# Causal attention: scores reduced in units of up to 1024 columns, held in two slots of two PSUM banks

### What is the reference?

```python
qkv = x @ in_proj_w.T + in_proj_b
q, k, v = jnp.split(qkv, 3, axis=-1)
...
scores = jnp.einsum('bqhd,bkhd->bhqk', q, k) * d ** (-0.5)
scores = jnp.where(_mask(s)[None, None], -jnp.inf, scores)   # masks j > i
attn = jax.nn.softmax(scores, axis=-1)
ctx = jnp.einsum('bhqk,bkhd->bqhd', attn, v).reshape(b, s, e)
return ctx @ out_proj_w.T + out_proj_b
```

### What does the change do?

The score units become one query tile by at most 1024 keys (24 per head instead of 40) in two slots of two banks each, banks 0 to 3. PE computes such a unit in one or two pieces of at most 512 columns; the first piece waits until the unit two before it is reduced, and the last one signals DVE. DVE reduces both banks with one instruction. `mpart` holds two partial maxima for each query tile instead of four, and an elementwise maximum joins them. The ring of the transposed products and of the turned maximum shrinks from four banks (3 to 6) to three (4 to 6). In a round, transposed products 0 to 2 of the next round are issued in turn with the score pieces, and the fourth one after the values.

```diff
--- before.py
+++ after.py
@@ -1333,7 +1333,7 @@
         self.vh = sb("vh", [P, 2, TILES, self.MV])
         self.qs = sb("qs", [P, self.NBUF, SEQ], BF16)
         self.ks = sb("ks", [P, self.NBUF, SEQ], BF16)
-        self.mpart = sb("mpart", [P, 2, TILES, 4])
+        self.mpart = sb("mpart", [P, 2, 2, TILES])
         self.loaded, self.zeroed = g.sem("ca_loaded"), g.sem("ca_zeroed")
 
     def load(self, sp):
@@ -1374,8 +1374,8 @@
     place = {i: (q, s) for q in range(NG) for s, i in enumerate(tiles_of[q])}
     pos = {i: q * CH + s * P for i, (q, s) in place.items()}
 
-    s_units = [(i, quarter, min((i + 1) * P, (quarter + 1) * CH) - quarter * CH)
-               for i in range(JT) for quarter in range(4) if (i + 1) * P > quarter * CH]
+    s_units = [(i, hf, min((i + 1) * P, (hf + 1) * 2 * CH) - hf * 2 * CH)
+               for i in range(JT) for hf in range(2) if (i + 1) * P > hf * 2 * CH]
     NSU = len(s_units)
 
     def valid(j, q):
@@ -1385,7 +1385,7 @@
     NTU = sum(len(r) for r in rounds)
     before_round = [sum(len(r) for r in rounds[:j]) for j in range(JT + 1)]
 
-    weight = [cols // P for i, quarter, cols in s_units]
+    weight = [cols // P for i, hf, cols in s_units]
     PER_HEAD = sum(weight)
     done_by = []
     n_done, w_done = 0, 0
@@ -1540,7 +1540,7 @@
                     if q == rounds[j][0]:
                         wait(act, pv_mm, r - 1)
                     n = valid(j, q) * P
-                    nc.scalar.activation(pt[:, r % 2, q, 0:n], ps[:, 3 + slot_after["unit", r, q] % 4, 0:n], ACT.Exp
+                    nc.scalar.activation(pt[:, r % 2, q, 0:n], ps[:, 4 + slot_after["unit", r, q] % 3, 0:n], ACT.Exp
                                          ).then_inc(exp_done, 1)
                     k += 1
 
@@ -1569,26 +1569,30 @@
                                           start=False, stop=(k == 1), skip_group_check=True)
                 return mm
 
-            def score(u):
+            def score(u, c0):
 
                 head, n = divmod(u, NSU)
-                i, quarter, cols = s_units[n]
+                i, hf, cols = s_units[n]
                 b = head % NBUF
+                slot = 2 * (u % 2)
                 if n == 0:
                     pe.wait_ge(heads_in[b], 192 * (head // NBUF + 1))
-                wait(pe, max_done, u - 2)
-                diag = quarter * CH + cols == (i + 1) * P
-                mm = nc.tensor.matmul(ps[:, u % 3, 0:cols], qs[0:HALF, b, pos[i]:pos[i] + P],
-                                      ks[0:HALF, b, quarter * CH:quarter * CH + cols],
+                if c0 == 0:
+                    wait(pe, max_done, u - 1)
+                w = min(CH, cols - c0)
+                diag = hf * 2 * CH + c0 + w == (i + 1) * P
+                mm = nc.tensor.matmul(ps[:, slot + c0 // CH, 0:w], qs[0:HALF, b, pos[i]:pos[i] + P],
+                                      ks[0:HALF, b, hf * 2 * CH + c0:hf * 2 * CH + c0 + w],
                                       start=True, stop=not diag, skip_group_check=True)
                 if diag:
-                    mm = masked(ps[:, u % 3, cols - P:cols], 0)
-                mm.then_inc(s_mm, 1)
+                    mm = masked(ps[:, slot + c0 // CH, w - P:w], 0)
+                if c0 + w == cols:
+                    mm.then_inc(s_mm, 1)
 
             def ring_free(at):
 
-                if at >= 4:
-                    kind, n = t_ring[at - 4]
+                if at >= 3:
+                    kind, n = t_ring[at - 3]
                     if kind == "turn":
                         pe.wait_ge(m_split, 4 * n + 1)
                     else:
@@ -1598,7 +1602,7 @@
                 at = slot_after["turn", head]
                 pe.wait_ge(mx_done, head + 1)
                 ring_free(at)
-                nc.tensor.transpose(ps[0:JT, 3 + at % 4, 0:P], mx[:, :], g.ident[:, :]).then_inc(mT_mm, 1)
+                nc.tensor.transpose(ps[0:JT, 4 + at % 3, 0:P], mx[:, :], g.ident[:, :]).then_inc(mT_mm, 1)
 
             def turned(r, q):
                 if r >= BH * JT:
@@ -1613,11 +1617,11 @@
                 if j == 0 and q == rounds[j][0]:
                     pe.wait_ge(m_in, 48 * (h + 1))
                 diag = place[j][0] == q
-                mm = nc.tensor.matmul(ps[:, 3 + at % 4, 0:n], ks[HALF:P, b, j * P:j * P + P],
+                mm = nc.tensor.matmul(ps[:, 4 + at % 3, 0:n], ks[HALF:P, b, j * P:j * P + P],
                                       qs[HALF:P, b, q * CH:q * CH + n],
                                       start=True, stop=not diag, skip_group_check=True)
                 if diag:
-                    mm = masked(ps[:, 3 + at % 4, n - P:n], HALF)
+                    mm = masked(ps[:, 4 + at % 3, n - P:n], HALF)
                 mm.then_inc(t_mm, 1)
 
             def values(r):
@@ -1632,8 +1636,12 @@
                                           start=(j == 0), stop=(j == JT - 1 - q), skip_group_check=True)
                 mm.then_inc(pv_mm, 1)
 
-            for u in scores_in(-1):
-                score(u)
+            def pieces(r):
+
+                return [(u, c0) for u in scores_in(r) for c0 in range(0, s_units[u % NSU][2], CH)]
+
+            for u, c0 in pieces(-1):
+                score(u, c0)
             for h in turned_in(0):
                 turn_max(h)
             for q in range(NG):
@@ -1641,13 +1649,14 @@
             for r in range(BH * JT):
                 for h in (turned_in(r) if r > 0 else ()):
                     turn_max(h)
-                todo = scores_in(r)
-                for n in range(max(NG, len(todo))):
+                todo = pieces(r)
+                for n in range(max(3, len(todo))):
                     if n < len(todo):
-                        score(todo[n])
-                    if n < NG:
+                        score(*todo[n])
+                    if n < 3:
                         turned(r + 1, n)
                 values(r)
+                turned(r + 1, 3)
 
             pe.wait_ge(inv_done, 1)
             for b in range(4):
@@ -1699,23 +1708,26 @@
 
             def reduce(u):
                 head, n = divmod(u, NSU)
-                i, quarter, cols = s_units[n]
+                i, hf, cols = s_units[n]
                 col_ = place[i][0] * 4 + place[i][1]
+                slot = 2 * (u % 2)
                 dve.wait_ge(s_mm, u + 1)
                 if n == 0:
                     wait(dve, mx_done, head - 1)
-                v.tensor_reduce(mpart[:, head % 2, col_, quarter:quarter + 1], ps[:, u % 3, 0:cols], AX.X, ALU.max
+                v.tensor_reduce(mpart[:, head % 2, hf, col_:col_ + 1],
+                                ps[:, slot:slot + 2, :].rearrange("p a b -> p (a b)")[:, 0:cols], AX.X, ALU.max
                                 ).then_inc(max_done, 1)
                 if n == NSU - 1:
                     dve.wait_ge(max_done, NSU * (head + 1))
                     wait(dve, mT_mm, head)
-                    v.tensor_reduce(mx[:, :], mpart[:, head % 2, :, :], AX.X, ALU.max).then_inc(mx_done, 1)
+                    v.tensor_tensor(mx[:, :], mpart[:, head % 2, 0, :], mpart[:, head % 2, 1, :], ALU.max
+                                    ).then_inc(mx_done, 1)
 
             def split_max(head):
                 dve.wait_ge(mT_mm, head + 1)
                 wait(dve, m_in, 48 * head)
                 ms = 4 * head
-                bank = 3 + slot_after["turn", head] % 4
+                bank = 4 + slot_after["turn", head] % 3
                 v.tensor_scalar(nm[:, :], ps[0:JT, bank, 0:P], -1.0, None, ALU.mult).then_inc(m_split, 1)
                 dve.wait_ge(m_split, ms + 1)
                 v.tensor_copy(mrow[:, 0, :], nm[:, :]).then_inc(m_split, 1)
```

### What does the profiler show before the change?

One profiled execution on the slowest core, in us unless ns is written; L12 is line 12 of the kernel. 1 busy time (PEld: TensorE's weight loads), 2 busy tenths in 40 slices (PEclk: granted clock), 3 DMA queues, 4 the chain that ended last, 5 costly groups with the idle time before them and its releaser, 6 DMA issues. The chain is left out here.

```text
span 4306.5 us, 104413 instructions
## 1 busy us (share of the span) xinstructions
PE 3888.8 (90%) x42696; PEld 2746.9 (64%) x42696; DVE 3575.5 (83%) x4657; ACT 3122.8 (73%) x4047; POOL 2112.8 (49%) x1197
## 2 busy tenths in 40 slices
PE   6899999999999999966888879999999999999997
PEld 4577777777777777752333357777777777777775
DVE  4788888888888888847888568888888888888884
ACT  1677777777777787732777657777777777887774
POOL 1555565555555555530000055555566555555552
PEclk8899999999999999986999989999999999999998
DMA  2111111111111111101111021111111111111110
GB/s 83 56 39 33 55 35 31 58 33 49 44 33 54 39 34 35 32 15 53 33 34 34 12 96 43 30 53 39 34 59 33 49 44 33 54 39 34 34 33 20
DMA packets 96178, 177.76 MB, mean 41 GB/s; under 512 B 19708, under 2 KB 62200, under 8 KB 93944
## 3 DMA queue, kind: packets, MB, share of 16 engines
q1 hardware_dynamic: 93784, 172.53, 13.3%
q10 hardware_dynamic: 2080, 0.79, 0.1%
HBM read 54.38 MB, written 4.26 MB: 14 GB/s over the span
## 5 line engine op out<-in xcount | busy, mean ns | idle before, releaser
L1025 POOL TENSOR_TENSOR f_rot<-f_rot 128x1024 f32<-128x1024 f32 x192 | 452.8, 2358 | 488.4 <-DVE f_rot L838 488.4
L1038 POOL TENSOR_TENSOR f_kn<-f_rot,f_ny 128x1024 f32<-128x1024 f32 x192 | 367.3, 1913 | 620.7 <-DVE f_ny L913 620.7
L833 DVE TENSOR_TENSOR f_rot<-f_ps,f_tab 128x1024 f32<-128x1024 f32 x384 | 464.7, 1210 | 189.1 <-PE f_ps L474 147.2
L1033 POOL TENSOR_TENSOR f_rot<-f_rot 128x1024 f32<-128x1024 f32 x192 | 454.6, 2368 | 137.3 <-DVE f_rot L838 137.2
L1029 POOL TENSOR_TENSOR f_prob<-f_prob,f_sinv 128x1024 f32<-128x1024 f32 x192 | 365.5, 1904 | 212.0 <-DVE f_sinv L876 212.0
L1543 ACT ACTIVATE ca_pt<-ca_ps 128x256 f32<-128x256 f32 (+3 forms) x928 | 326.9, 426 | 196.5 <-PE ca_ps L1568 124.7
L838 DVE TENSOR_TENSOR f_rot<-f_ps,f_tab 128x1024 f32<-128x1024 f32 x384 | 466.2, 1214 | 0.0
L743 ACT ACTIVATE f_aT<-f_ps 64x1024 f32<-64x1024 f32 x384 | 390.9, 1018 | 95.6 <-PE f_ps L565 88.5
L736 ACT ACTIVATE f_sq<-f_ps 128x1024 f32<-128x1024 f32 x192 | 196.8, 1025 | 360.9 <-DVE f_rot L838 360.9
L508 PE MATMUL f_ps<-f_w_qkv,f_xst 128*128 128x512 f32 x768 | 370.9, 605 | 76.3 <-DVE f_hT L865 76.3
L717 ACT ACTIVATE f_qT<-f_ps 64x1024 f32<-64x1024 f32 x384 | 389.2, 1014 | 69.0 <-PE f_ps L482 66.7
(11 more groups left out here) (175 smaller groups left out, 8378.0 us busy)
## 6 DMA issues: line engine op xcount, KB each, us to landing
f_vB<-f_vA SPq DMA_DIRECT2D x192, 384.0 KB, 3.6
f_vB<-f_vA SPq DMA_DIRECT2D x192, 128.0 KB, 3.4
f_w_qkv<-in_Wqkv SPq DMA_DIRECT2D x12, 1536.0 KB, 8.4
f_xst<-za SPq DMA_DIRECT2D x192, 64.0 KB, 1.8
f_w_o<-in_Wo SPq DMA_DIRECT2D x12, 512.0 KB, 5.2
f_w<-in_W SPq DMA_DIRECT2D x12, 341.0 KB
f_rope<-in_rope SPq DMA_DIRECT2D x2, 1536.0 KB, 13.5
parts_scratch<-ca_part SPq DMA_DIRECT2D x6, 512.0 KB, 2.6
```

What stands on the lines that cost most here:

```text
L833: nc.vector.tensor_tensor(rot1[:, x, :].rearrange("p (h d) -> p h d", d=DH), src, cos.to_broadcast([P, HEADS, DH]), ALU.mult)
L1025: nc.gpsimd.tensor_tensor(rot1[:, 0, :], rot1[:, 0, :], rot2[:, 0, :], ALU.add).then_inc(q_add, 1)
L1033: nc.gpsimd.tensor_tensor(rot1[:, 1, :], rot1[:, 1, :], rot2[:, 1, :], ALU.add).then_inc(k_add, 1)
L1038: nc.gpsimd.tensor_tensor(heads(kn[:, e, :]), heads(rot1[:, 1, :]), each_head(ny[:, HEADS:2 * HEADS]), ALU.mult).then_inc(k_n, 1)
```

### How long did it take before?

| | before |
|---|---|
| median of 3 runs | 4308.11 us (4301.64 to 4308.27) |
| the profiled execution | 4308.27 us, span 4306.5 us |
| PE busy (matmul) | 3888.8 us, 90% |
| DVE busy | 3575.5 us, 83% |
| ACT busy | 3122.8 us, 73% |
| POOL busy | 2112.8 us, 49% |
| causal attention, of the span | about 1960 to 2470 us |
| DVE reductions of scores (L1707) | 640 instructions |
| ACT exponentials (L1543) | 928 instructions |
| granted PE clock, mean | 0.971 |

### What was predicted before the run?

No engine alone was taken to set the pace (PE, DVE, ACT busy 53, 51, 44 of 60 us). Gains of 12.5 us against costs of 9 gave about -4 us: 4304 us, range 4286 to 4324.

### Did it help?

The kernel now needs 1.1% more time.

The changed kernel takes 4351.35 us (median of 6 runs, 4346.97 to 4365.84) against 4304.27 us for the kernel before beside it. The ratio is 1.0113, with a 95% interval of 1.0097 to 1.0129: slower, by about 47 us.

What follows compares the result with a forecast made beforehand.

Steps and rivals of the forecast that it cites:

- the opening: Opening stretch of the causal attention, nothing beside the scores: 23 merged reductions were to gain 2.5 us more.
- this late product: Late rounds: fourth transposed product and its exponential must end before the next values; 0.1 us for each of five, 7 us.
- the tail: End of the causal attention: the fourth product behind the values was to cost 2 us, since latency counts there.
- ACT's 28 busy us of the last 45: In the tail: ACT busy only 28 of 45 us, taken to mean that latency counts; cost put at 2 us.
- 0.1 us per merged reduction: DVE score reductions: 55 to 145 ns saved per merge, counted as 0.1 us; 1.6 us of DVE time per head.
- the load wait: PE's DMA wait before the next head's first score: hides nine of sixteen merges; seven behind it save 0.7 us per head.
- the strongest way to a slower time: Behind the load wait: two score slots and the late fourth product leave DVE idle 1 us more per head, giving 4320 us.

### Why was the prediction wrong?

The forecast was 4304 us, about 4 us faster, within 4286 to 4324; the kernel took 4351 us, 47 us more than before.

**The main cause.** The transposed products (the scores computed once more with keys on the partitions, whose exponentials ACT takes) lost one of their four PSUM banks, and with it much of the overlap of PE and ACT. With three banks a product waits until the exponential of the product three before it has read its bank. PE's waits for an exponential ahead of a transposed product rose from 17.6 us (55 times) to 249.5 us (548 times); most of that is idle time of the weight load, which also took the place of a wait for a score bank, so it shows where PE stops and not how much was lost. With the bank taken and the fourth product moved behind the values, but the scores left untouched, the kernel took 4343.87 us against 4305.71: 38 of the 47 us. That run has the last head of the changed kernel to the hundredth, 26.77 us against 21.15 before, although no scores are computed in it, and its middle heads, 1 to 13, take 30.43 us (changed kernel 30.33, before 28.42). Most of the rest is the opening, the stretch up to the last row of head 0's maxima in which only scores run: it lengthened by 7.3 us, from 32.9 to 40.2 us, and in that run it took 32.9 us as before.

**The step that failed.** A head has 16 rounds, one for each key tile, and the change issues the fourth transposed product of a round only after the values of the round before. The prediction priced this late product at 0.1 us for each of five late rounds per head, 7 us in all, and 2 us in the tail. It named the three banks, but had no term for a wait on a bank. It placed the cost rightly: in one middle head rounds 8 to 12 took 6.27 us after the change against 4.63 before, and rounds 5 to 8 took no longer (5.83 against 6.09). But that is about 0.41 us a round, four times the 0.1 us. In the last head two late rounds grew from 1.00 and 1.10 us to 1.49 and 1.59 us, and the earlier ones lengthened as well. The middle heads lost 1.9 us each, head 14 4.1 us and head 15 5.6 us, where the 7 and 2 us had meant 0.5 us for a head and 2 us for the tail. Moving the fourth product alone cost 16 us (4321.82); taking the bank alone, in the old order, cost 47 us (4352.7); both together 38 us. So the two don't add up, and the late order, harmful by itself, is no dearer than the old one once the bank is gone: in the old order the fourth product waits for the first exponential of its own round and holds back the values behind it.

**The slack that was not there.** The prediction read ACT's 28 busy us of the last 45 as a sign that only latency counts there. But 12 of the 45 us lie behind the last head. In that head itself ACT was busy 19.1 and PE 21.4 of 21.5 us, and ACT ran 20 exponentials in 5.84 us with no gap. Four banks were enough to keep it so, and three were not. After the change ACT idles 0.40 to 0.62 us ahead of each of four late rounds, and PE has a gap of 0.16 to 0.36 us ahead of the product that found no bank in ten rounds of the last head, 0.36 us in six of them, released by an exponential each time. The Trainium skill, in Perfetto Trace Analysis, section Optimization Strategy, says that a gap which repeats through a stretch can mean that SBUF or PSUM is too small to allocate the next tile; the changed kernel's trace agrees with it.

**The gain that was counted did not come.** The prediction took 0.1 us per merged reduction, of which 10 us were to shorten the heads. It took DVE for the engine that sets the length of a head behind the load wait, from one stretch of 5.87 us without a break; but in the rest of that head DVE idled 0.33, 0.23, 0.66 and 0.78 us, waiting for PE. DVE's busy time did fall through merging, but by 54 to 63 ns per merge, 14 to 16 us in all, and once PE and ACT took turns DVE was not what the middle heads waited for: with the merged reduction undone in the changed kernel they took 30.35 us against 30.33, and the whole 4347.21 us, no more than with it. The Trainium skill, in Perfetto Trace Analysis, section Optimizing Scalar/DVE Operations, puts the overhead of a DVE instruction on PSUM at about 125 ns and says that larger operations can help if the engine is saturated. An estimate by that figure would be 32 us for 256 merges; 14 to 16 us were measured, and DVE was busy 45.6 of 60 us, so it was not saturated.

**The opening went the other way.** It was to gain 2.5 us (23 merges at 0.1 us are 2.3) and lost 7.3. The prediction counted only DVE's time per instruction, not the hand-off. With PE at the 1.2 GHz level of its clock (granted clock 0.50, in both kernels), two slots of up to 1024 columns and narrow units between wide ones, PE gets a slot back only when the wide reduction has ended, and while PE fills it DVE has only a narrow unit left to do: it idled 0.53 to 0.93 us ahead of a wide unit and the narrow one behind it, where it had reduced 40 units with no gap before. In the same slots, the merge undone made the opening 1.0 us longer in the one trace of each, so the merge seems to help there; the slots cost far more. The part of the clock in this was not tried.

**What was right.** The prediction said that what is gained or lost ahead of a wait for the next head's operands disappears in that wait. The first part of a head, up to the next head's first score, was held at 13.67 us by the load of its operands, and took 13.75 us after the change: what was lost ahead of that point disappeared in the load wait. And the strongest way to a slower time, DVE idle for want of slots and because of the late product, had the right sign; but it was put at 1 us per head and 4320 us, and in the middle heads DVE's idle time grew mostly with the small ring, not with the score slots: from 2060 to 2400 us its reductions waited 51.1 us for PE before the change, 69.0 us with the bank and the order alone changed, and 79.1 us after the whole change, while a middle head was as long in both (30.43 and 30.33 us).

### What carries over to other kernels?

A bank moved from one pipeline to another is paid for by the one that loses it: for that pipeline, count the units in flight per round against the banks left, and name the wait that its next unit takes on. Look for a stretch where it runs alone, and cut the window where the work ends; an engine without a gap there has no slack to give. Larger instructions for an engine save only what it stands for in the chain at that place, and with fewer and larger units the hand-off must be worked out for the slowest clock and the narrowest unit beside the widest.

### What did the runs show of the hardware?

Reducing a unit of 640 to 1024 columns in PSUM by two instructions instead of one cost DVE only 54 to 63 ns more of busy time (14 to 16 us over 256 such units). Alone, one reduction of 512 columns lasts 683 ns and one of 1024 lasts 1222 ns, a difference of 144 ns per pair: neighbours on the engine overlap, so the length of one instruction overstates what merging saves. At a granted clock of 0.50, in the opening, PE took 1.35 us for two bf16 matmuls of 512 columns and one of 384, and DVE 1.22 us for the reduction of 1024 columns.
